# Where the first five projections of an attention block stand, which bank they write, and when the weights are prepared

## The chip, the cores and the metric

The kernel runs on one core of a Trainium2 chip. Its engines are TensorE (PE in the profile, with its weight loads as PEld), VectorE (DVE), ScalarE (ACT), GpSimd (POOL) and SyncE (SP); each takes its own instructions in program order and waits on semaphores for the others. The metric is the device time of one execution in microseconds (us), as the median of several runs.

## The reference, cut to what matters

The input `x` is 4 x 1024 x 128. Two blocks follow each other, each added to its input after a layer norm:

```python
y = layernorm(x)                              # heads: 16 of size 8
scores = einsum("bhtk,bhsk->bhts", y, y) / sqrt(8)
o = einsum("bhts,bsc->bhtc", softmax(scores), y)   # every head weighs all 128 channels
x = x + layernorm(o.reshape(b, t, 16 * 128) @ weight)       # weight: 2048 x 128
...
x = x + layernorm(gated_ffn(layernorm(x)))    # W_r, W_k, W_v: 128 x 128
```

The large product of every head's `o` (128 channels) with its 128 x 128 block of `weight` is what the kernel calls a projection. All outputs are float32.

## The kernel before, in words

**Steps and quads.** The work is cut into 128 steps: 8 rows of 512 query positions, times 16 heads. A step `j` is done in two quads, `k = 2j` and `2j + 1`; a quad is 4 blocks of 128 keys against 512 queries. Every engine runs its own loop over `k` from 0 to 256 and a few more, and what it does in iteration `k` is written out by hand:

- PE: `score(k)` (L554, four matmuls into `ps_s`), then `products(k - 4)` (L573 to L575, twelve matmuls into `ps_o`), then in some iterations `project(j)` (L589 to L591, twelve small matmuls).
- ScalarE: `weigh(k)` (L740), the exponential of `ps_s` into `e_f`; then the jobs on the weights; then `scale(j)` (L752), four instructions that read a projection out of PSUM and divide it by the sum of the softmax; then, in even quads, `take_o(j)` (L745), which reads the finished `ps_o` into `o_hi`.
- GpSimd: `cast(k)` (L411) issues a DMA that copies `e_f` into `e_hi` as float16.
- VectorE: `split_o(j)` (L1123, writes `o_neg`), `invert(j)` (L1129), `add(j)` (L1136, L1139), `split_quad(k - 2)` (L1117, the rest of the float16 copy, `e_lo`; it waits for the cast's DMA), then the jobs on the weights, then sums for the next batch (L978).
- SP: loads the operands of `score` for step `k / 2 + 4` (L317, L324) and some other transfers.

The main waits are these. `score(k)` waits for `weigh(k - 1)`, since `ps_s` is one buffer. `weigh(k)` waits for `split_quad(k - 4)`. `products(k)` waits for `split_quad(k)`, and in an even quad `k = 2j` also for `split_o(j - 2)`, which frees the half of `ps_o`. `project(j)` waits for `split_o(j)` and, as all projections write one bank `ps_r`, for `scale(j - 1)`.

**When a step is projected.** The function `step_at(k, lead)` says which step stands in quad `k`: the first `EARLY` steps stand one per quad in a row, the later ones one per two quads. `project` has lead 8, `scale` and `invert` 9, `add` 10. With `EARLY = 4`, steps 0 to 3 are projected in quads 12 to 15, step 4 in 16, step 5 in 18. Steps 0 to 3 are late because the weights have to be prepared first.

**Preparing the weights.** `square_weights` (ScalarE, L812, quad 5) squares and sums them; `weight_sum` (PE, L505, quad 6) adds over the partitions into `ps_x`; `keep_weight_sum` (ScalarE, L816, quad 6) copies that out; `weight_scale` (VectorE, L1095 to L1101, quad 7) makes a scale of it; `weights_high` (ScalarE, L759, quad 9) writes `w_hi`; `weights_low` (VectorE, L1107, quad 10) writes `w_lo`; `weights_neg` (ScalarE, L765, quad 10) writes `w_neg`. `project(0)` needs all three. The bank `ps_x` is otherwise used for transposes at the very start, from quad 20 on for the weights of the second block (`turn_ffn_weights`), and later for that block's matmuls.

Of the kernel before, what the change touches and what calls it, by code (L numbers as in the profile page):

```python
# [9 lines left out]
ACT = mybir.ActivationFunctionType  # L10
AX = mybir.AxisListType

P = 128
BANK = 512
# [5 lines left out]
LAG = 4  # L20
# [1 line left out]
EH_RING = 6  # L22
OP_RING = 4
O_RING = 4
EARLY = 4
ROUNDED = 2
SPAN = 42
FFN_NORM = 36
# [5 lines left out]
def sandwich(nc, x, weight, w_r, w_k, w_v, mu_r, mu_k, out):  # L34
    B, T, C = x.shape
# [21 lines left out]
    with ctx:  # L57
# [14 lines left out]
        ps_r = ctx.enter_context(nc.psum_tensor("ps_r", [P, BANK], F32))  # L72
# [133 lines left out]
        def ge(eng, s, value):  # L206

            if value > 0:
                eng.wait_ge(s, value)
# [28 lines left out]
        def next_batch(k):  # L238

            b = k // (2 * PER_ROW) + 1  # L240
            return (b, k % (2 * PER_ROW)) if b < B else (None, None)

        def step_at(k, lead):

# [215 lines left out]
        def _(pe):  # L460
# [74 lines left out]

            def turn_ffn_weights():
                pe.wait_ge(f_in, 80)
                pe.wait_ge(w_summed, 1)
                for i in range(3):
                    mm = nc.tensor.transpose(ps_x[:, i * P:(i + 1) * P], wf[:, i, :], ident[:])  # L540
                mm.then_inc(f_turned, 1)
# [37 lines left out]

            def project(j):  # L580
                pe.wait_ge(o_split, j + 1)
                ge(pe, scaled, j)
                if j == 0:
                    pe.wait_ge(w_based, H)
                    pe.wait_ge(w_split, 1)
                    pe.wait_ge(w_ready, 1)
                for i in range(RB):
                    dst, here = ps_r[:, i * P:(i + 1) * P], slice(i * P, (i + 1) * P)
                    nc.tensor.matmul(dst, o_hi[:, j % O_RING, here], w_hi[:, j % H, :], start=True, stop=False)  # L589
                    nc.tensor.matmul(dst, o_hi[:, j % O_RING, here], w_lo[:, j % H, :], start=False, stop=False)  # L590
                    mm = nc.tensor.matmul(dst, o_neg[:, j % O_RING, here], w_neg[:, j % H, :], start=False, stop=True)  # L591
                mm.then_inc(projected, 1)
# [28 lines left out]
            for k in range(LAST):  # L621
                if k == LAG + 1:
                    products(1, range(2))
                if k < QUADS:
                    score(k)
                if k == 0:
                    turn_y(0, 0)
                    turn_top(0)
                if k == 1:
                    turn_y(0, 1)  # L630
                    spread_top(0)
                if k == 2:
                    turn_shift(0)
                    first_operands(1)
                if k == LAG - 1:
                    products(0)
                if k == LAG + 1:
                    products(1, range(2, 4))
                if 2 <= k - LAG < QUADS:
                    products(k - LAG)  # L640
                if k == LAG + 2:
                    weight_sum()
                if k == 20:
                    turn_ffn_weights()
                j = step_at(k, LAG + 4)
                if j is not None and j < LAST_STEP:
                    project(j)
                for r, o in rows_at(k):
                    row_part(o, r)
                b, o = next_batch(k)  # L650
                if b is not None:
                    if o == PER_ROW + 9:
                        turn_y(b, 0)
                    if o == PER_ROW + 13:
                        turn_top(b)
                    if o == PER_ROW + 15:
                        spread_top(b)
                    if o == PER_ROW + 18:
                        turn_y(b, 1)
                    if o == PER_ROW + 21:  # L660
                        turn_shift(b)
# [58 lines left out]
        def _(act):  # L720
# [27 lines left out]
            def scale(j):  # L748
                act.wait_ge(den_ok, j + 1)
                ge(act, added, j - 1)  # L750
                for i in range(RB):
                    ins = nc.scalar.activation(part[:, j % 2, i, :], ps_r[:, i * P:(i + 1) * P], ACT.Identity,  # L752
                                               scale=rden[:, j % 2, i:i + 1])
                ins.then_inc(scaled, 1)

# [99 lines left out]
            for k in range(LAST):  # L855
                if k < QUADS:
                    weigh(k)
                if k == 0:
                    take_first_t(1)
                    take_y(0, 0)  # L860
                if k == 1:
                    take_y(0, 1)
                if k == 2:
                    take_shift(0)
                if k == 3:
                    take_first_s(1)
                    take_second_t()
                if k == 5:
                    square_weights()
                if k == 6:  # L870
                    keep_weight_sum()
                if k == 9:
                    weights_high()
                if k == 10:
                    weights_neg()
                if k == 20:
                    turn_in_ffn_weights()
                j = step_at(k, LAG + 5)
                if j is not None and j < LAST_STEP - 1:
                    scale(j)  # L880
                j = (k - LAG - 2) // 2
                if (k - LAG - 2) % 2 == 0 and 0 <= j < LAST_STEP:
                    take_o(j)
                for r, o in rows_at(k):
                    row_part(o, r)
                b, o = next_batch(k)
                if b is not None:
                    if o == PER_ROW + 6:
                        square_batch(b)
                    if o == PER_ROW + 10:  # L890
                        take_y(b, 0)
                    if o == PER_ROW + 20:
                        take_y(b, 1)
                    if o == PER_ROW + 22:
                        take_shift(b)
# [67 lines left out]
        def _(dve):  # L963
# [162 lines left out]
            def invert(j):  # L1126
                dve.wait_ge(projected, j + 1)
                ge(dve, scaled, j - 1)
                dve.reciprocal(rden[:, j % 2, :], ps_r[:, C - 1:BANK:C]).then_inc(den_ok, 1)  # L1129

            def add(j):
                r, h = j // H, j % H
# [110 lines left out]
            for k in range(LAST):  # L1243
                j = (k - LAG - 3) // 2
                if (k - LAG - 3) % 2 == 0 and 0 <= j < LAST_STEP:
                    split_o(j)
                j = step_at(k, LAG + 5)
                if j is not None and j < LAST_STEP:
                    invert(j)
                j = step_at(k, LAG + 6)  # L1250
                if j is not None and j < LAST_STEP - 1:
                    add(j)
                if 0 <= k - 2 < QUADS:
                    split_quad(k - 2)
                if k == 2:
                    round_quad(1)
                if k == 3:
                    weight_columns()
                    for h in range(H // 2):
                        weight_base(h)  # L1260
                if k in (4, 5):
                    for h in range(H // 4):
                        weight_base(H // 4 * (k - 2) + h)
                if k == 7:
                    weight_scale()
                if k == 10:
                    weights_low()
                for r, o in rows_at(k):
                    row_part(o, r)
                b, o = next_batch(k)  # L1270
                if b is not None:
                    if o in (12, 13, 17, 18):
                        first = 2 * (12, 13, 17, 18).index(o)
                        batch_sums(b, range(first, first + 2))
                    if o == 22:
                        batch_moments(b)
                    if o == 28:
                        batch_newton(b)
                    if o in (30, 31):
                        batch_normalize(b, range(4 * (o - 30), 4 * (o - 30) + 4))  # L1280
                    if o == PER_ROW + 2:
                        batch_split(b)
                    if o == PER_ROW + 12:
                        batch_squares(b)
                    if o == PER_ROW + 14:
                        batch_top(b)
                    if o == PER_ROW + 16:
                        batch_bound(b)
                    if o == PER_ROW + 17:
                        batch_shift(b)  # L1290
# [140 lines left out]
```

## Time and profile before

| what | value |
|---|---|
| median of 3 runs | 940.27 us (938.65 to 940.49) |
| the profiled execution | 939.03 us |
| its span, first to last instruction | 937.2 us |
| granted clock of TensorE, mean | 0.999 |
| busy share of the span: PE, PEld, DVE, ACT, POOL | 97%, 47%, 92%, 81%, 23% |

The table is read as one execution of the kernel: the rows and shares come from the profiled one, and the runs say how much the time moves from one to the next. Shares are averages over the whole span. The change touches quads 5 to 20, which lie in the first 90 us.

### The profile page before, as it was taken

What the parts mean: (1) busy time and instruction counts of PE and PEld (TensorE: products, weight loads), DVE (VectorE), ACT (ScalarE), POOL (GpSimd) and SP (SyncE); (2) the same over time, 40 slices, a digit from 0 to 9 for tenths busy, and PEclk for the clock granted to TensorE, in tenths of its full rate; (3) what the DMA queues carried; (4) which work ended last, traced back from release to release, by engine and by line L of the source; (5) the groups of instructions that cost most, each with busy time, mean ns of one, the idle gap of its engine ahead of it and who ended that gap; (6) DMA issues with size and microseconds to landing.
All of it is one profiled execution on the core that took longest, in us unless ns stands there. A gap on an engine that the chain in (4) does not pass through costs nothing.

```text
span 937.2 us, 17734 instructions
## 1 busy us (share of the span) xinstructions
PE 909.7 (97%) x6057; PEld 440.0 (47%) x6057; DVE 863.3 (92%) x1207; ACT 755.8 (81%) x1052; POOL 211.4 (23%) x344
## 2 busy tenths in 40 slices
PE   4989999999999999999999999999999999999995
PEld 2344444445544445444444454444454444544453
DVE  7989899999899999999989999999989998999977
ACT  7877878788788878888778878888878887788855
POOL 2111321221131413213122322222113131131110
PEclk9999999999999999999999999999999999999999
DMA  7999999999899998999889998899989998999830
GB/s 216 211 211 184 212 195 200 222 199 198 178 181 200 184 178 173 213 189 223 181 179 188 186 196 173 174 223 212 192 179 183 196 188 164 185 187 196 172 68 24
DMA packets 100618, 173.65 MB, mean 185 GB/s; under 512 B 21040, under 2 KB 63408, under 8 KB 100528
## 3 DMA queue, kind: packets, MB, share of 16 engines
q0 software_dynamic: 36576, 133.19, 74.0%
q1 hardware_dynamic: 63952, 39.32, 15.3%
q8 instruction: 49, 0.80, 0.3%
q14 instruction: 41, 0.34, 0.1%
HBM read 28.77 MB, written 10.49 MB: 42 GB/s over the span
## 4 chain that ended last, share of the span: by engine, by line
PE 92%; DVE 3%; issue 3%; ACT 1%; DMA 1%; POOL 0%; POOLq 0%; DVEq 0%; ACTq 0%
PE ps_o L573 25%; PE ps_o L574 23%; PE ps_o L575 23%; PE ps_s L554 9%; PE ps_r L589 3%; PE ps_r L590 3%; PE ps_r L591 3%; PE ps_x L606 1%; PE ps_x L616 1%; PE ps_x L612 1%; DMA e_hi<-e_f 1%; ACT part L752 0%; PE ps_x L475 0%; ACT e_f L740 0%; DMA xs<-in_L_attn_x_dram 0%
## 5 line engine op out<-in xcount | busy, mean ns | idle before, releaser
L1117 DVE TENSOR_TENSOR e_lo<-e_f,e_hi 128x2048 f16<-128x2048 f32 x256 | 584.7, 2284 | 37.3 <-DMA e_hi<-e_f 36.5
L740 ACT ACTIVATE e_f<-ps_s 128x2048 f32<-128x2048 f32 x256 | 481.1, 1879 | 150.8 <-PE ps_s L554 142.1
L573 PE MATMUL ps_o<-e_hi,y_hi 128*128 128x512 f16 x1024 | 391.1, 382 | 0.2 <-DVE o_neg L1123 0.2
L574 PE MATMUL ps_o<-e_lo,y_hi 128*128 128x512 f16 x1024 | 388.6, 379 | 0.0
L575 PE MATMUL ps_o<-e_hi,y_lo 128*128 128x512 f16 x1024 | 388.4, 379 | 0.0
L411 POOL DMA_DIRECT2D e_hi<-e_f x254 | 137.6, 542 | 675.4 <-ACT e_f L740 615.1
L573 PEld LDWEIGHTS ps_o<-e_hi,y_hi 128*128 128x128 f16 x1024 | 99.6, 97 | 149.1 <-issue 48.6
L575 PEld LDWEIGHTS ps_o<-e_hi,y_lo 128*128 128x128 f16 x1024 | 100.3, 98 | 121.3 <-issue 0.6
L752 ACT ACTIVATE part<-ps_r,rden 128x128 f32<-128x128 f32 x508 | 144.7, 374 | 10.1 <-DVE rden L1129 9.8
L574 PEld LDWEIGHTS ps_o<-e_lo,y_hi 128*128 128x128 f16 x1024 | 100.3, 98 | 91.2 <-issue 0.6
L554 PE MATMUL ps_s<-op_t,op_s 32*128 32x512 f16 x1024 | 102.6, 388 | 3.9 <-ACT e_f L740 3.5
L589 PE MATMUL ps_r<-w_hi,o_hi 128*128 128x128 f16 x508 | 91.6, 219 | 1.6 <-ACT part L752 1.6
L591 PE MATMUL ps_r<-w_neg,o_neg 128*128 128x128 f16 x508 | 91.6, 219 | 0.0
L590 PE MATMUL ps_r<-w_lo,o_hi 128*128 128x128 f16 x508 | 91.6, 219 | 0.0
L1139 DVE TENSOR_TENSOR acc<-acc,part 128x512 f32<-128x512 f32 x119 | 82.8, 696 | 9.1 <-ACT part L752 8.5
L1123 DVE SCALAR_TENSOR_TENSOR o_neg<-o_hi,ps_o 128x512 f16<-128x512 f16 x127 | 85.9, 676 | 4.4 <-ACT o_hi L745 4.4
L745 ACT ACTIVATE o_hi<-ps_o 128x512 f16<-128x512 f32 x127 | 75.4, 594 | 1.3 <-PE ps_o L575 1.3
L589 PEld LDWEIGHTS ps_r<-w_hi,o_hi 128*128 128x128 f16 x508 | 49.7, 98 | 17.9 <-issue 3.5
L554 PEld LDWEIGHTS ps_s<-op_t,op_s 32*128 32x128 f16 x1024 | 26.5, 91 | 66.6 <-issue 50.1
L590 PEld LDWEIGHTS ps_r<-w_lo,o_hi 128*128 128x128 f16 x508 | 49.7, 98 | 14.4
L591 PEld LDWEIGHTS ps_r<-w_neg,o_neg 128*128 128x128 f16 x508 | 49.7, 98 | 0.0
L1129 DVE RECIPROCAL rden<-ps_r 128x4 f32<-128x4 f32 x127 | 22.2, 175 | 5.1 <-PE ps_r L591 5.1
(228 smaller groups left out, 410.1 us busy)
## 6 DMA issues: line engine op xcount, KB each, us to landing
e_hi<-e_f POOLq DMA_DIRECT2D x254, 512.0 KB, 5.0
op_t<-scr_t SPq DMA_DIRECT2D x496, 32.0 KB, 3.7
op_s<-scr_s SPq DMA_DIRECT2D x496, 16.0 KB, 3.3
scr_s<-yT SPq DMA_DIRECT2D x12, 256.0 KB, 4.1
scr_t<-yT SPq DMA_DIRECT2D x12, 256.0 KB, 4.8
out_dram<-res SPq DMA_DIRECT2D x7, 256.0 KB, 4.5
xs<-in_L_attn_x_dram SPq DMA_DIRECT2D x3, 512.0 KB, 6.3
w_last<-in_L_attn_weight_dram SPq DMA_DIRECT2D x1, 1024.0 KB, 11.2
```

The lines of the kernel that those rows point to most:

```text
L411: nc.gpsimd.dma_start(flat(e_hi[:, ring]), flat(e_f[:, k % EF_RING])).then_inc(cast_in[ring], 16)
L554: mm = nc.tensor.matmul(ps_s[:, g, :], op_s[here, slot, q * P:(q + 1) * P], op_t[here, slot, :], start=True, stop=True)
L573: nc.tensor.matmul(dst, y_hi[:, b % 2, s, :], e_hi[:, ring, g, :], start=(q == 0 and g == 0), stop=False)
L574: nc.tensor.matmul(dst, y_hi[:, b % 2, s, :], e_lo[:, ring, g, :], start=False, stop=False)
L575: mm = nc.tensor.matmul(dst, y_lo[:, b % 2, s, :], e_hi[:, ring, g, :], start=False, stop=(q == 1 and g == 3))
L589: nc.tensor.matmul(dst, o_hi[:, j % O_RING, here], w_hi[:, j % H, :], start=True, stop=False)
L590: nc.tensor.matmul(dst, o_hi[:, j % O_RING, here], w_lo[:, j % H, :], start=False, stop=False)
L591: mm = nc.tensor.matmul(dst, o_neg[:, j % O_RING, here], w_neg[:, j % H, :], start=False, stop=True)
L740: nc.scalar.activation(e_f[:, k % EF_RING], ps_s[:], ACT.Exp, scale=1.0 / ROOT).then_inc(weighed, 1)
L752: ins = nc.scalar.activation(part[:, j % 2, i, :], ps_r[:, i * P:(i + 1) * P], ACT.Identity, scale=rden[:, j % 2, i:i + 1])
L1117: dve.tensor_tensor(flat(e_lo[:, ring]), flat(e_f[:, k % EF_RING]), flat(e_hi[:, ring]), ALU.subtract).then_inc(split, 1)
L1123: dve.scalar_tensor_tensor(out=o_neg[:, j % O_RING, :], in0=o_hi[:, j % O_RING, :], scalar=2.0 ** O_BITS, in1=ps_o[:, j % 2, :], op0=ALU.m ...
```

## The change

Projections of steps 0 to 4 now alternate between two banks: odd steps write `ps_x`, even ones `ps_r`, and `project(j)` for these steps waits for `scale(j - 2)` only. `EARLY` becomes 5, so steps 0 to 4 stand in quads 13 to 17 and step 5 in 18 as before; `scale` and `invert` follow in quads 14 to 18, `add` in 15 to 19. Squares, `weight_sum`, its copy, `weight_scale` and `weights_low` move one quad later, `weights_neg` two; `weights_high` stays in quad 9. `turn_ffn_weights` waits for `scale(3)`, the last reader of `ps_x` among them.

```diff
-EARLY = 4
+EARLY = 5
...
+        def projected_ps(j):
+
+            return ps_x if j < EARLY and j % 2 else ps_r
...
             def turn_ffn_weights():
                 pe.wait_ge(f_in, 80)
-                pe.wait_ge(w_summed, 1)
+                pe.wait_ge(scaled, EARLY - 1)
...
             def project(j):
                 pe.wait_ge(o_split, j + 1)
-                ge(pe, scaled, j)
+                ge(pe, scaled, j - 1 if j < EARLY else j)
...
-                    dst, here = ps_r[:, i * P:(i + 1) * P], slice(i * P, (i + 1) * P)
+                    dst, here = projected_ps(j)[:, i * P:(i + 1) * P], slice(i * P, (i + 1) * P)
...
-                if k == LAG + 2:
+                if k == LAG + 3:
                     weight_sum()
...
-                    ins = nc.scalar.activation(part[:, j % 2, i, :], ps_r[:, i * P:(i + 1) * P], ACT.Identity,
+                    ins = nc.scalar.activation(part[:, j % 2, i, :], projected_ps(j)[:, i * P:(i + 1) * P], ACT.Identity,
...
-                if k == 5:
+                if k == 6:
                     square_weights()
-                if k == 6:
+                if k == 7:
                     keep_weight_sum()
                 if k == 9:
                     weights_high()
-                if k == 10:
+                if k == 12:
                     weights_neg()
...
-                dve.reciprocal(rden[:, j % 2, :], ps_r[:, C - 1:BANK:C]).then_inc(den_ok, 1)
+                dve.reciprocal(rden[:, j % 2, :], projected_ps(j)[:, C - 1:BANK:C]).then_inc(den_ok, 1)
...
-                if k == 7:
+                if k == 8:
                     weight_scale()
-                if k == 10:
+                if k == 11:
                     weights_low()
```

## Rows read from the trace of the kernel before

**Rows 1.** Two stretches: length; busy PE, PEld, DVE, ACT, POOL; clock, DMA share, GB/s.
```profile
42.00:58.00 16.00, 14.40 (x95) 6.36 (x92) 15.97 (x16) 12.67 (x12) 2.63 (x5) 1.00 1.03 228
200.00:900.00 700.00, 700.00 (x4627) 338.26 (x4625) 656.08 (x857) 575.93 (x803) 165.78 (x258) 1.00 0.92 188
```

**Rows 2.** Waits of PE, 12 to 80 us: us in total, times, longest.
```profile
PE ps_r L589 <- ACT part L752: 1.6, 4, 0.4
```

**Rows 3.** Timeline of PE: start, duration, instruction [idle before, released by].
```profile
29.76 0.40 PE L554 MATMUL ps_s<-op_t,op_s 32*128 32x512 f16 x4 [0.67 <-ACT e_f L740]
...
36.35 0.40 PE L554 MATMUL ps_s<-op_t,op_s 32*128 32x512 f16 x4
...
39.38 0.40 PE L554 MATMUL ps_s<-op_t,op_s 32*128 32x512 f16 x4
...
49.54 0.40 PE L554 MATMUL ps_s<-op_t,op_s 32*128 32x512 f16 x4 [0.98 <-ACT e_f L740]
...
53.50 0.39 PE L554 MATMUL ps_s<-op_t,op_s 32*128 32x512 f16 x4
...
53.82 0.39 PE L573 MATMUL ps_o<-e_hi,y_hi 128*128 128x512 f16 x1
...
57.76 0.39 PE L554 MATMUL ps_s<-op_t,op_s 32*128 32x512 f16 x4
```

**Rows 4.** Timeline of ScalarE.
```profile
29.51 1.90 ACT L812 ACTIVATE w_neg<-w_raw 128x2048 f16<-128x2048 f32 x1
...
41.59 1.98 ACT L759 ACTIVATE w_hi<-xs,ws 128x2032 f16<-128x2032 f32 x1
43.48 1.87 ACT L740 ACTIVATE e_f<-ps_s 128x2048 f32<-128x2048 f32 x1
45.23 1.91 ACT L765 ACTIVATE w_neg<-w_hi 128x2048 f16<-128x2048 f16 x1
47.03 0.59 ACT L745 ACTIVATE o_hi<-ps_o 128x512 f16<-128x512 f32 x1
...
53.94 1.88 ACT L740 ACTIVATE e_f<-ps_s 128x2048 f32<-128x2048 f32 x1 [1.59 <-PE ps_s L554]
55.72 1.14 ACT L752 ACTIVATE part<-ps_r,rden 128x128 f32<-128x128 f32 x4
...
74.03 1.88 ACT L740 ACTIVATE e_f<-ps_s 128x2048 f32<-128x2048 f32 x1
...
77.72 1.88 ACT L740 ACTIVATE e_f<-ps_s 128x2048 f32<-128x2048 f32 x1 [1.33 <-PE ps_s L554]
```

**Rows 5.** Timeline of VectorE.
```profile
38.31 0.15 DVE L1095 TENSOR_SCALAR w_bits<-w_sum 128x1 f32<-128x1 f32 x1
...
39.75 2.29 DVE L1117 TENSOR_TENSOR e_lo<-e_f,e_hi 128x2048 f16<-128x2048 f32 x1
...
47.07 2.33 DVE L1107 SCALAR_TENSOR_TENSOR w_lo<-xs,ws,w_hi 128x2032 f16<-128x2032 f32 x1
49.32 0.68 DVE L1123 SCALAR_TENSOR_TENSOR o_neg<-o_hi,ps_o 128x512 f16<-128x512 f16 x1
49.92 4.49 DVE L1117 TENSOR_TENSOR e_lo<-e_f,e_hi 128x2048 f16<-128x2048 f32 x2
54.32 0.48 DVE L978 BATCH_NORM_STATS2 stats<-xs 128x6 f32<-128x128 f32 x2
```

**Rows 6.** Only the cast issued at 41.99 us, that of quad 9: its landing.
```profile
DMA to landing us min/median/max: 7.2/7.2/7.2
```

**Rows 7.** All casts of the kernel: their landing.
```profile
DMA to landing us min/median/max: 4.1/5.0/7.7
```

**Rows 8.** Timeline of SP's issues: start, duration of four together.
```profile
69.36 2.90 SPq L324 DMA_DIRECT2D op_t<-scr_t  x4
...
169.43 5.76 SPq L317 DMA_DIRECT2D op_s<-scr_s  x4
```

**Rows 9.** DMA issues of the page: size, median us from issue to landing.
```profile
op_t<-scr_t SPq DMA_DIRECT2D x496, 32.0 KB, 3.7
```

## The prediction

> **What bounds the kernel now.** I first asked where TensorE (PE) sets the pace. From 200 to 900 us it is busy 700.00 of 700.00 us at clock 1.00 [rows 1], so nothing that the change does among its quads can shorten that stretch; a microsecond won before it must arrive there unspent. The wins must come from the stretch in which PE still waits. The list of waits names four waits of `project` (L589) for ScalarE's `scale` (L752), 0.4 us each [rows 2]. Those idle times are counted from modelled ends of the matmul before, so I measured the loss by the rhythm instead. Write S(k) for the start of the score of quad k. A quad without a projection takes 39.38 - 36.35 = 3.03 us [rows 3]; one with a projection that does not wait takes 3.69 (exponentials at 74.03 and 77.72, [rows 4]). S(13) to S(14) takes 57.76 - 53.50 = 4.26 [rows 3]: 0.57 us lost, four times, 2.3 in all. One more stands in the rows: S(12) sat 0.98 us behind the exponential, and ScalarE shows why, `weights_high` (1.98) and `weights_neg` (1.91) stand around the exponential of quad 10 [rows 3, 4]. With the 2.3 that is about 3.3 us to be had up to S(19), of 937.
>
> Beside PE two other things are full here, and this decides the case. From 42 to 58 us VectorE (DVE) is busy 15.97 of 16.00 us and the DMA engines' share is 1.03 [rows 1]. VectorE's order there: the splits of quads 7 and 8, `weights_low` at 47.07, `split_o(2)` at 49.32, the splits of quads 9 and 10 from 49.92, then sums at 54.32 [rows 5]. None of these rows shows a wait for the cast's DMA, but the cast of quad 9, issued at 41.99, took 7.2 us to land [rows 6]: at 49.2. `weights_low` fills just that time.
>
> **The change part by part.** The working goes quad by quad; no instruction or DMA is added or dropped, and no DMA issue is moved.
>
> Squares, `weight_sum` and its copy, one quad later. Before, the square (1.90) stands ahead of the exponential of quad 6. After, that exponential starts 0.44 us behind its score (53.50 to 53.94, [rows 3, 4]): 29.76 + 0.44 = 30.20. An exponential holds ScalarE for 1.78 us (53.94 to 55.72, [rows 4]) and its result is out after 1.88. Then follow the square (1.90), `take_o(0)` (0.59 in its row, of which the next instruction overlaps 0.1 as it does with an exponential) and the exponential of quad 7, at 30.20 + 1.78 + 1.90 + 0.49 = 34.37, out at 36.25. S(8) comes at 36.3; it was 36.35 [rows 3]. Sum: 0. The wait is moved by a quad, and `weight_sum` hides in it.
>
> `weight_scale`, one quad later. It took 39.75 - 38.31 = 1.44 us ahead of the split of quad 6 and now stands behind it: 38.31 + 2.2 + 1.44 = 42.0 [rows 5]. `weights_high` waits for it: 42.0 instead of 41.59, so the exponential of quad 10 starts at 44.0 instead of 43.48 [rows 4] and S(11) = 44.0 + 1.88 + 0.1 = 46.0, half a us later than before. This is a new, small wait.
>
> `weights_neg` out of quad 10. ScalarE goes from that exponential (44.0 + 1.78 = 45.8) to `take_o(2)` and on to the exponential of quad 11 at 46.4, out at 48.3. S(12) = 46.0 + 3.03 = 49.0, was 49.54 [rows 3]. Quad 12 now has no projection: S(13) = 52.05. In quad 12 `weights_neg` (1.80: 45.23 to 47.03) stands ahead of `take_o(3)` and the exponential of quad 13: 49.45 + 1.78 + 1.80 + 0.5 = 53.5, out at 55.4. S(14) wants it at 52.05 + 3.69 = 55.75: hidden, with 0.3 us to spare. If that cover were gone, S(14) would wait as long as it is short.
>
> `weights_low` behind the split of quad 9. This costs. VectorE is done with `split_o(2)` at 47.07 + 0.60 = 47.7, and now meets the cast of quad 9, which lands at 49.2: 1.5 us idle. Then split 2.25 (51.45), `weights_low` 47.07 to 49.32 = 2.25 (53.7), split of quad 10 2.2 (55.9), sums 0.4 (56.3), `split_o(3)` 0.69 (57.0) [rows 5, 6]. Queued behind are the products of quad 10, which need `split_o(3)`; PE gets there at 55.75 + 0.32 = 56.1 [rows 3] and starts at 57.1. Stall: 1.0 us. The first projection itself, at the end of quad 13's products (52.05 + 3.03 = 55.1), finds `weights_low` (53.7) and `weights_neg` (53.1) done.
>
> A page of the Trainium skill would see it otherwise: "DMA: Bandwidth & Descriptors", section "Anatomy of one DMA — SWDGE (gpsimd) path", fits a DMA of GpSimd's queue as 2.0 us plus bytes over 436e3 per us. For the cast's 512 KB that is an estimate of 3.2 us, so the cast would be there at 45.2 and VectorE would not idle. The casts of this kernel take 4.1 to 7.7 us, median 5.0, and this one 7.2 [rows 6, 7]; the sum goes by the row.
>
> Two banks. From S(15) = 57.1 + 3.37 = 60.5 the quads 15 to 17 run without waiting for `scale`: `project(2)` needs `scale(0)`, not `scale(1)`. Is `scale(0)` in time? `invert(0)` stands on VectorE behind the split of quad 11 and two sums: 57.0 + 2.2 + 0.4 = 59.6. ScalarE waits for it from 58.0 on, and behind it wait `take_o(4)` and the exponential of quad 15, which is out at 59.7 + 1.0 + 0.5 + 1.9 = 63.1. S(16) comes at 60.5 + 3.69 = 64.2, so 1.1 us of cover hides it. S(17) = 67.9, S(18) = 71.6. In quad 18 `project(5)` falls back to the old rule and waits for `scale(4)` of the same quad: one 0.57 remains. S(19) = 71.6 + 3.69 + 0.57 = 75.9. Before, it was 77.72 - 0.44 = 77.3 [rows 4]. By then the same six projections are done in both kernels. `scale` and `invert` out of the second bank are not in the trace. Lower bound: the 1.14 us of [rows 4], as the instructions keep their shapes. Upper bound: twice that, of which ScalarE has 0.6 to spare in a quad (3.69 less 1.78, 1.0 and half a `take_o`, 0.3), so 0.4 to 0.5 for each of the steps 1 and 3, 0.9 in all. I take nothing, since the shape's own row is the nearest.
>
> **Sum**, as before less after: S(8) 36.35 - 36.3, nothing; S(11) half a us lost; S(12) 49.54 - 49.0 = 0.5 won; S(18), the first score with five projections done in both kernels, 73.6 (74.03 - 0.44, [rows 4]) - 71.6 = 2.0 won; S(19) 77.3 - 75.9 = 1.4, since the wait of `project(5)` takes 0.57 back. From there on both kernels have done the same work and PE has no wait to spend it in [rows 1], so 1.4 us reach the end. The profiled execution took 939.03 (span 937.2), so it would take 937.6; it lies 1.24 under the median of the runs, 940.27, and against that the forecast is **938.9**, a change of 0.15%. Under 0.2% (1.9 us) a measurement of this kernel can't tell from no change, so I forecast no change that shows.
>
> Bounds of the unknown: the cast of quad 9. With the shortest landing, 4.1 us [rows 7], VectorE never idles, the stall of 1.0 goes and the gain is 2.4. With the longest, 7.7, it is 0.9. I take 7.2, since the casts, loads and queue order just ahead of it stay as they are. The wait of `weights_high` is worth 0 to 0.5.
>
> **The rivals.** *The cover holds* (23%): the cast lands before 47.7 because the cast of quad 6 leaves 1.2 us earlier (its exponential starts at 30.20, not behind the square at 29.51 + 1.90, [rows 4]) and so empties the queue. The gain is 2.4, to 2.9 if `weights_high` doesn't wait either: 937.4 to 937.9. For it: the median landing of 5.0 [rows 7]. Against: DMA share 1.03 [rows 1]. The page named above gives this case too.
>
> *Nothing arrives* (17%): waits return in other clothes. VectorE's chain is 1 us later still (cast at 50.2), or ScalarE behind `invert(0)` uses up its 1.1 us. Each us of lateness costs a us of S(15). From a landing at 50.6 on nothing is left: 939.6 to 941.0. That the two banks free nothing, since `scale` is bound by VectorE anyhow, is in this case; against it speaks that VectorE keeps up with an unwaiting PE from 200 to 900 us, busy 656.08 of 700.00 [rows 1].
>
> *Slower* (12%, most of it past 0.2%): operand loads late. SP issues them back to back; those for the score of quad 20 are issued by 69.36 + 2.90 = 72.3 and land some 3.7 us later [rows 8, 9], at 76.0. S(20) moves from 80.3 to 78.9, so 2.9 us of cover are left. Four issues took 5.76 us elsewhere [rows 8]; if PE's earlier casts slow three such sets by 2.3 each, the load lands at 82.9 and S(20) loses 4.0: 942.9. It decides from a landing after 78.9.
>
> **How the numbers follow.** Forecast 48% (gain 0.7 to 2.0), cover 23%, nothing 17%, slower 12%. The range, 937.3 to 940.9, leaves out the slower tail and gains over 3 us. Faster by more than 0.2%: nearly all of the cover case and a third of the forecast's 48%, by the spread of the runs: 0.37. Slower by more than 0.2%: 0.10. The rest, 0.53, is the same. The forecast's own range is 938.2 to 939.6.
>
> **What would show it.** Right: no PE wait for `scale` in quads 14 to 17 and one in quad 18; VectorE idle for the cast's DMA just ahead of the split of quad 9; the products of quad 10 waiting for `o_neg` about 1 us; S(19) at 75.9. Wrong: no DVE wait at the split of quad 9 (then 2.4), a PE wait at S(14) or S(16) for the exponential, or at S(20) for operand loads.

## The result, and the profile after

| | before | after |
|---|---|---|
| median of 20 runs | 940.24 us (938.65 to 941.59) | 938.42 us (936.38 to 939.86) |
| ratio to before | | 0.998, 95% interval 0.9973 to 0.9986 |
| the profiled execution, its span | 939.03, 937.2 us | 938.51, 936.7 us |

The change makes the kernel 1.8 us faster, 0.2%; by the interval 1.3 to 2.5 us. The forecast was 1.4. The sum came out near, but what eats the rest of the gain is not what the forecast named. The forecast was also of no change that shows; the interval leaves 1 out, so this one does show.

In the code after, lines lie 4 further down from `projected_ps` on: `score` is L558, `project` L593, `weigh` L744, `scale` L756. First PE's waits from 12 to 85 us (us in total, times, longest), the view of [rows 2], of the changed kernel:

```profile
PE ps_s L558 <- ACT e_f L744: 2.8, 5, 0.9
PE ps_s L558 <- DMA op_t<-scr_t: 1.6, 2, 1.0
...
PE ps_r L593 <- ACT part L756: 0.4, 1, 0.4
```

The four waits for `scale` are one, as forecast. But `score` now waits twice for the load of its operands, a wait that the kernel before did not have. PE's timeline, against [rows 3], shows where:

```profile
36.47 0.40 PE L558 MATMUL ps_s<-op_t,op_s 32*128 32x512 f16 x4 [0.38 <-ACT e_f L744]
...
45.77 0.39 PE L558 MATMUL ps_s<-op_t,op_s 32*128 32x512 f16 x4 [0.16 <-ACT e_f L744]
...
56.22 0.39 PE L558 MATMUL ps_s<-op_t,op_s 32*128 32x512 f16 x4 [0.64 <-DMA op_t<-scr_t]
...
64.67 0.39 PE L558 MATMUL ps_s<-op_t,op_s 32*128 32x512 f16 x4 [1.00 <-DMA op_t<-scr_t]
...
75.56 0.22 PE L593 MATMUL ps_r<-w_hi,o_hi 128*128 128x128 f16 x1 [0.41 <-ACT part L756]
```

These are S(8), S(11), S(14), S(16) and the projection of step 5 in quad 18. ScalarE, against [rows 4]:

```profile
27.83 1.88 ACT L744 ACTIVATE e_f<-ps_s 128x2048 f32<-128x2048 f32 x1 [0.50 <-PE ps_s L558]
...
41.96 1.99 ACT L763 ACTIVATE w_hi<-xs,ws 128x2032 f16<-128x2032 f32 x1
43.86 1.86 ACT L744 ACTIVATE e_f<-ps_s 128x2048 f32<-128x2048 f32 x1
...
51.02 1.90 ACT L769 ACTIVATE w_neg<-w_hi 128x2048 f16<-128x2048 f16 x1
...
76.77 1.88 ACT L744 ACTIVATE e_f<-ps_s 128x2048 f32<-128x2048 f32 x1 [0.86 <-PE ps_s L558]
...
895.10 1.88 ACT L744 ACTIVATE e_f<-ps_s 128x2048 f32<-128x2048 f32 x1 [2.27 <-PE ps_s L558]
```

The first of these is the exponential of quad 5, the last but one that of quad 19, the last that of quad 255. The same first and last of the kernel before:

```profile
27.74 1.88 ACT L740 ACTIVATE e_f<-ps_s 128x2048 f32<-128x2048 f32 x1 [0.50 <-PE ps_s L554]
...
895.80 1.88 ACT L740 ACTIVATE e_f<-ps_s 128x2048 f32<-128x2048 f32 x1 [2.27 <-PE ps_s L554]
```

In the profiled executions the exponential of quad 5, ahead of which the change touches nothing, starts between 27.22 and 27.95 us, so all kernels below are compared by two distances: from the exponential of quad 5 to that of quad 19, and to that of quad 255. From quad 5 to 19 the kernel before takes 77.72 - 27.74 = 49.98 us and the changed one 76.77 - 27.83 = 48.94: 1.04 won. To quad 255 it is 868.06 and 867.27: 0.79 won. A profile is one execution and need not be a typical one: those of e1 and e2 took the longest time of all their runs, those of e7 and e10 the shortest. VectorE, against [rows 5]:

```profile
47.12 0.68 DVE L1127 SCALAR_TENSOR_TENSOR o_neg<-o_hi,ps_o 128x512 f16<-128x512 f16 x1
47.89 2.29 DVE L1121 TENSOR_TENSOR e_lo<-e_f,e_hi 128x2048 f16<-128x2048 f32 x1
50.10 2.33 DVE L1111 SCALAR_TENSOR_TENSOR w_lo<-xs,ws,w_hi 128x2032 f16<-128x2032 f32 x1
52.34 2.28 DVE L1121 TENSOR_TENSOR e_lo<-e_f,e_hi 128x2048 f16<-128x2048 f32 x1
54.55 0.48 DVE L982 BATCH_NORM_STATS2 stats<-xs 128x6 f32<-128x128 f32 x2
```

The split of quad 9 starts at 47.89, right behind `split_o(2)`: the 1.5 us of idling that the forecast put there are not in this trace. The cast of quad 9, issued at 42.12, landed at 47.8, sooner than the one of [rows 6]:

```profile
DMA to landing us min/median/max: 5.7/5.7/5.7
```

What comes later instead is SP. Its issues in the changed kernel (start, duration; L321 loads `op_s`, L328 `op_t`, in the order of steps 6, 7 and 8; L345 loads the next batch's input, L291 writes a constant):

```profile
34.58 5.32 SPq L321 DMA_DIRECT2D op_s<-scr_s  x4
39.94 3.06 SPq L328 DMA_DIRECT2D op_t<-scr_t  x4
43.04 0.45 SPq L345 DMA_DIRECT2D xs<-in_L_attn_x_dram  x1
43.53 3.94 SPq L321 DMA_DIRECT2D op_s<-scr_s  x4
47.52 4.96 SPq L328 DMA_DIRECT2D op_t<-scr_t  x4
52.52 0.46 SPq L291 DMA_DIRECT2D scr_s<-eighth  x1
53.02 3.75 SPq L321 DMA_DIRECT2D op_s<-scr_s  x4
56.81 3.27 SPq L328 DMA_DIRECT2D op_t<-scr_t  x4
```

SP never pauses here, and it did not in the kernel before. That kernel's rows for `op_s` of step 6 and `op_t` of steps 7 and 8, and then its S(16):

```profile
34.65 2.90 SPq L317 DMA_DIRECT2D op_s<-scr_s  x4
...
46.47 3.08 SPq L324 DMA_DIRECT2D op_t<-scr_t  x4
...
53.59 3.18 SPq L324 DMA_DIRECT2D op_t<-scr_t  x4
```

```profile
66.29 0.39 PE L554 MATMUL ps_s<-op_t,op_s 32*128 32x512 f16 x4
```

In the changed kernel the four `op_t` loads of step 7 are out by 52.5 and the last lands at 56.2, when S(14) can start; those of step 8 are out by 60.1, and S(16) waits until 64.67. In the kernel before, the same loads were out by 49.6 and 56.8 and had landed at 52.5 and 59.8, while S(14) and S(16) came at 57.76 and 66.29. So they had 5.2 and 6.5 us of cover, the time between a load's landing and the score that needs it. It shrank from both sides: without its waits PE would be there 2.2 and 2.6 us earlier, and SP is 2.9 and 3.3 us later. Two rows make SP late, `op_s` of step 6 with 5.32 us (2.90 before) and `op_t` of step 7 with 4.96 (3.08). Together they are 4.3 us longer, and other rows give 1.4 of it back.

### The profile page after: what moved, and what is told of

Same layout as the page of the kernel before. It is cut to its first block, busy times and chain, and to the rows that moved or that the text cites. A ratio compares the mean times of both kernels' runs of the same rounds, so it can differ in the third digit from the quotient of the medians.

```text
span 936.7 us, 17734 instructions
## 1 busy us (share of the span) xinstructions
PE 909.5 (97%) x6057; PEld 440.1 (47%) x6057; DVE 864.2 (92%) x1207; ACT 755.9 (81%) x1052; POOL 213.2 (23%) x344
## 4 chain that ended last, share of the span: by engine, by line
PE 90%; SPq 4%; DVE 2%; DMA 1%; ACT 1%; issue 1%; POOLq 0%; DVEq 0%; POOL 0%; ACTq 0%
PE ps_o L577 25%; PE ps_o L579 22%; PE ps_o L578 22%; PE ps_s L558 8%; PE ps_r L593 3%; PE ps_r L595 3%; PE ps_r L594 3%; SPq L321 2%; SPq L328 2%; PE ps_x L610 1%; PE ps_x L620 1%; PE ps_x L616 1%; DMA op_t<-scr_t 1%; ACT e_f L744 0%; DMA scr_s<-yT 0%
## 5 line engine op out<-in xcount | busy, mean ns | idle before, releaser
L744 ACT ACTIVATE e_f<-ps_s 128x2048 f32<-128x2048 f32 x256 | 481.3, 1880 | 145.6 <-PE ps_s L558 136.9
L756 ACT ACTIVATE part<-ps_r,rden 128x128 f32<-128x128 f32 x500 | 142.4, 374 | 14.3 <-DVE rden L1133 14.0
L558 PE MATMUL ps_s<-op_t,op_s 32*128 32x512 f16 x1024 | 102.5, 388 | 4.8 <-ACT e_f L744 2.8
L593 PE MATMUL ps_r<-w_hi,o_hi 128*128 128x128 f16 x500 | 90.2, 219 | 0.4 <-ACT part L756 0.4
L558 PEld LDWEIGHTS ps_s<-op_t,op_s 32*128 32x128 f16 x1024 | 26.4, 91 | 67.4 <-issue 49.2
L593 PEld LDWEIGHTS ps_r<-w_hi,o_hi 128*128 128x128 f16 x500 | 48.9, 98 | 15.4 <-issue 0.9
```

The costliest lines, as they stand in the source:

```text
L558: mm = nc.tensor.matmul(ps_s[:, g, :], op_s[here, slot, q * P:(q + 1) * P], op_t[here, slot, :], start=True, stop=True)
L744: nc.scalar.activation(e_f[:, k % EF_RING], ps_s[:], ACT.Exp, scale=1.0 / ROOT).then_inc(weighed, 1)
L756: ins = nc.scalar.activation(part[:, j % 2, i, :], projected_ps(j)[:, i * P:(i + 1) * P], ACT.Identity, scale=rden[:, j % 2, i:i + 1])
```

## The experiments

All ratios are to the kernel before, measured beside it; each kernel's distances from the exponential of quad 5 are from its one profile, and so is the time from the last exponential to the end of the span.

| kernel | ratio, 95% interval | to quad 19 | to quad 255 | then to the end |
|---|---|---|---|---|
| before | 1 | 49.98 | 868.06 | 41.4 |
| changed | 0.998, 0.9973 to 0.9986 | 48.94 | 867.27 | 41.6 |
| e1 banks only | 0.998, 0.9971 to 0.9988 | 48.39 | 866.47 | 43.3 |
| e2 moves only | 0.9998, 0.999 to 1.0007 | 52.06 | 870.14 | 41.6 |
| e3 constant later | 0.9983, 0.9973 to 0.9994 | 47.40 | 868.40 | 42.9 |
| e4 `weights_low` in 10 | 0.9985, 0.9976 to 0.9994 | 48.28 | 867.28 | 41.5 |
| e5 step 5 too | 0.9983, 0.9974 to 0.9992 | 47.52 | 866.91 | 42.9 |
| e6 loads by GpSimd | 0.9995, 0.9983 to 1.0007 | 48.16 | 866.80 | 43.0 |
| e7 pad, before | 1.0004, 0.9995 to 1.0012 | 50.25 | 868.33 | 41.4 |
| e8 pad, changed | 0.9994, 0.9985 to 1.0002 | 49.13 | 870.26 | 41.6 |
| e9 constant by GpSimd | 0.9972, 0.9961 to 0.9982 | 46.80 | 865.02 | 42.9 |
| e10 banks, four waits | 0.9977, 0.9966 to 0.9988 | 47.90 | 865.98 | 41.4 |
| e11 changed again | one execution, 937.82 us | 48.72 | 867.04 | 41.6 |
| e12 as e10 and e9 | 0.9979, 0.997 to 0.9988 | 47.73 | 866.51 | 42.5 |

The theory after the result: the two banks remove waits for `scale`; the moves let PE start the projecting quads earlier; and what is won beyond some 1.7 us is spent where SP's operand loads, or the casts, are not there yet. The rivals: the forecast's own (VectorE idles for the cast of quad 9), and that the banks free nothing.

**e1**, the bank without the moves.

```diff
-EARLY = 5
+EARLY = 4
...
-                if k == 12:
+                if k == 10:
                     weights_neg()
```

and likewise the squares, the sum, the scale and `weights_low` back in their old quads.

> Only the second bank: EARLY stays 4, the weights are prepared where they were before. Theory of late operand loads (the two banks remove waits for scale; the squeeze then meets operand loads that SP issues too late): here the quads start no earlier than before up to S(14), the loads keep their cover, three of four waits of 0.57 us go, so 1.7 us faster than before (ratio 0.9982). Theory that scale is bound by VectorE anyhow and the banks free nothing: 0 to 0.3 us. Theory of the prediction: 1.7 us.

Measured: 938.39 against 939.91 us. PE's waits from 50 to 85 us are one for `scale` and 0.3 us for `split_o(2)`, none for a load:

```profile
PE ps_r L593 <- ACT part L756: 0.4, 1, 0.4
PE ps_o L577 <- DVE o_neg L1127: 0.3, 1, 0.3
```

1.59 us are won up to quad 19, and all 1.59 are still there at quad 255 (868.06 - 866.47). That the banks free nothing is refuted. The Trainium skill's page "Perfetto Trace Analysis", section "Optimizing Tensor Performance", asks for this, that groups of matmuls take turns among PSUM banks so that one group's evacuation overlaps the next group's matmuls; the trace agrees, with 1.59 us for three waits removed, 0.53 each.

**e2**, the moves without the bank.

```diff
-            return ps_x if j < EARLY and j % 2 else ps_r
+            return ps_r
...
-                ge(pe, scaled, j - 1 if j < EARLY else j)
+                ge(pe, scaled, j)
```

> Only the moves: EARLY 5, weights prepared later as in the changed kernel, but all projections write one bank with the old wait for scale. Late loads: S(13) at 51.8 as in the changed kernel, S(14) at 56.2 after an operand load, then a wait of 0.57 in each of five quads, which swallows the second late load; S(19) near 77.5, so no change from before (within 0.4 us). Theory of the prediction without late loads: 1.4 less 4 x 0.57 plus 1.0, near 0.1 to 0.9 us slower or no change. If the moves alone give 1 us or more, the banks are not what pays.

Measured: 940.29 against 939.91 us, no change, as expected. The profile took another way there: no load is late, S(14) comes at 55.40, and S(19) at 79.12, not near 77.5 (this execution took 941.04 us). Here, for once, the forecast's stall is to be seen. VectorE waits 2.03 us for the cast of quad 9, and `split_o(3)` comes 1.64 us too late for PE. VectorE's timeline, then PE's waits from 50 to 85 us:

```profile
46.86 0.68 DVE L1127 SCALAR_TENSOR_TENSOR o_neg<-o_hi,ps_o 128x512 f16<-128x512 f16 x1
49.57 2.29 DVE L1121 TENSOR_TENSOR e_lo<-e_f,e_hi 128x2048 f16<-128x2048 f32 x1 [2.03 <-DMA e_hi<-e_f]
51.78 2.33 DVE L1111 SCALAR_TENSOR_TENSOR w_lo<-xs,ws,w_hi 128x2032 f16<-128x2032 f32 x1
```

```profile
PE ps_r L593 <- ACT part L756: 2.8, 5, 1.1
PE ps_o L577 <- DVE o_neg L1127: 1.6, 1, 1.6
```

The cast landed after 7.8 us, and SP's loads of step 6 took 3.29 and 3.24 us: on time. In the changed kernel it was the other way round, 5.7 us and 5.32. In each of these two profiles one of the two was late.

**e3**, the changed kernel with SP's constant written later.

```diff
-                if k in (8, 10, 12):
-                    keep_eighth((k - 6) // 2)
+                if k in (22, 24, 26):
+                    keep_eighth((k - 20) // 2)
```

> The changed kernel, with SP's three writes of the constant (256 KB each, in quads 8, 10 and 12) put to quads 22, 24 and 26. Late loads: the operand loads for the scores of quads 16 and later go out some 0.5 to 2 us earlier, the wait of 1.0 us at S(16) goes, that of 0.64 at S(14) stays (nothing was taken from ahead of it): 0.6 to 1.2 us faster than the changed kernel, 2.4 to 3.0 faster than before (ratio about 0.997). Theory that the cast of quad 9 and VectorE set the pace: no difference from the changed kernel (ratio 0.998).

Measured: 938.39 against 939.91, no better than the changed kernel. Up to quad 19 its profile is 1.5 us ahead of that, more than expected: neither S(14) nor S(16) waits for a load, though nothing was taken from ahead of S(14)'s. Then all of it is lost. PE's waits from 85 to 200 us:

```profile
PE ps_s L558 <- DMA op_t<-scr_t: 2.5, 3, 1.3
```

These are S(34), S(42) and S(52), at 125, 153 and 189 us, behind the writes that were moved to quads 22 to 26. A late load moved is not a late load removed: in this execution SP had no room for the writes in that stretch either.

**e4**, the changed kernel with `weights_low` back in quad 10.

```diff
-                if k == 11:
+                if k == 10:
                     weights_low()
```

> The changed kernel, with weights_low back in quad 10, ahead of the split of quad 9. Theory of the prediction: VectorE no longer idles for the cast of quad 9, the products of quad 10 start up to 1.0 us earlier, 0 to 1.0 us faster than the changed kernel. Theory of late loads: the split of quad 9 comes 2.2 us later but is still there for its products at 52.2, S(14) waits for the operand load as before: no difference from the changed kernel, within 0.3 us (ratio 0.998).

Measured: 938.54 us, 0.9985, no difference that shows. In its profile neither S(14) nor S(16) waits for a load, but the products of quad 8 wait 0.85 us for `split_o(2)`, behind `weights_low`. So `weights_low` in quad 10 brings a wait for VectorE that neither profile of the changed kernel has. That S(14) finds its load there was not expected; it was out by 50.2, some 2 us earlier than in the changed kernel, with nothing changed on SP.

**e5**, the changed kernel with step 5 in the second bank too.

```diff
-            return ps_x if j < EARLY and j % 2 else ps_r
+            return ps_x if j <= EARLY and j % 2 else ps_r
...
-                ge(pe, scaled, j - 1 if j < EARLY else j)
+                ge(pe, scaled, j - 1 if j <= EARLY else j)
```

(`turn_ffn_weights` then waits for `scale(5)`.)

> The changed kernel, with the projection of step 5 in the second bank too, waiting for scale(3) instead of scale(4). By the rhythm the one wait left, 0.57 us in quad 18, goes: S(19) 0.57 us earlier. If operand loads are what limits the squeeze, part of it is lost to a later load: 0 to 0.57 us faster than the changed kernel. If not, 0.57 (ratio to before near 0.9975).

Measured: 938.85 against 940.45, 0.9983: no more than the changed kernel. The wait in quad 18 is gone, and its profile is 1.4 us ahead of the changed kernel's at quad 19 but only 0.4 at quad 255. PE's waits from 27 to 900 us:

```profile
PE ps_s L558 <- ACT e_f L744: 1.9, 4, 0.7
PE ps_o L577 <- DVE o_neg L1127: 1.1, 2, 0.8
PE ps_s L558 <- DMA op_t<-scr_t: 0.6, 2, 0.3
```

Of these, 0.30 us for a load (at 105 us) and 0.78 for VectorE (at 404 us) come behind quad 19. Up to quad 17 e5 is the changed kernel itself, and here neither S(14) nor S(16) waits for a load: the last `op_t` lands 0.9 us ahead of each.

**e6**, the changed kernel with the `op_s` loads of steps 7 to 16 issued by GpSimd.

```diff
+            def pool_load_s(j):
+                pool.wait_ge(scored, 2 * (j - OP_RING + 1))
...
+                for g in range(4):
+                    nc.gpsimd.dma_start(*op_s_load(j, g)).then_inc(pool_in[j % OP_RING], 16)
...
                 if ROUNDED <= k < QUADS:
                     cast(k)
+                if k % 2 == 0 and k // 2 + 3 < STEPS and by_pool(k // 2 + 3):
+                    pool_load_s(k // 2 + 3)
```

> The changed kernel, with the four op_s loads of steps 7 to 16 issued by GpSimd in place of SP, so that SP has half as many issues in the stretch from 42 to 105 us. Late operand loads as the cause: the waits of 0.64 and 1.00 us at S(14) and S(16) go, the products of quad 10 wait for split_o(3) by up to 1 us instead, S(19) at 74.6 to 75.6 against 76.3; 0.7 to 1.7 us faster than the changed kernel, ratio to before 0.9965 to 0.9975. Theory that the loads are late for the DMA engines' sake and not for SP's: the same bytes move, so no difference from the changed kernel. Against: the loads share a queue with the casts and could hold these up.

Measured: 939.16 us (936.97 to 943.08), 0.9995. In the profile the last `op_t` of steps 7 and 8 lands 4.8 and 7.6 us ahead of S(14) and S(16), no load is late, and the products of quad 10 wait 0.64 us for `split_o(3)`, as expected. But VectorE now waits for the casts of quads 10, 12 and 14 (0.60, 0.48 and 0.27 us), which share GpSimd's queue with the loads, and the runs scatter more than those of any other kernel. The ratio is not the expected 0.9965 to 0.9975. So the same bytes come in time when SP has half the issues, in this one profile, and this way of relieving SP does not pay.

**e7** and **e8**, a dose: four tiny issues more on SP ahead of the loads of step 7, in the kernel before and in the changed one.

```diff
+                if k == 6:
+                    for i in range(4):
+                        sp.dma_start(pad[i:i + 1, 0:64], eighth[i:i + 1, 0:64]).then_inc(padded, 16)
```

> The kernel before, with four more issues of SP (128 bytes each, some 0.4 us of SP's time each, 1.7 together) ahead of the operand loads of step 7. Late loads: before, these have some 4 us of cover at S(14) and S(16), so nothing changes (within 0.3 us). If SP's queue already set the pace before, 1 to 1.7 us slower.

> The same four issues in the changed kernel. Late loads: there the cover at S(14) and S(16) is gone, so all of it arrives: 1.2 to 1.7 us slower than the changed kernel, near the time of before (ratio 0.9995 to 1.0). Theory of the prediction (cover of 2.9 us for the loads): no difference from the changed kernel.

Measured: before, 941.0 against 940.45 us, no change that shows (1.0004); changed, 939.75 us, 0.9994, where the changed kernel alone has 0.998. By the two intervals the loss of the changed kernel lies between 0.3 and 2.3 us, with 1.3 in the middle; that of the kernel before, between -0.5 and 1.1. So the runs alone do not tell the two apart. In the traces, no load is waited for in the kernel before; in the changed one PE waits from 50 to 200 us (lines lie 7 further down here)

```profile
PE ps_s L565 <- DMA op_t<-scr_t: 3.6, 2, 1.9
PE ps_r L600 <- ACT part L763: 0.4, 1, 0.4
```

1.7 of it at S(14), the other 1.9 at S(52), at 190 us. But S(16) no longer waits, so up to quad 19 the four issues cost 0.2 us in the changed kernel (49.13 - 48.94) and 0.3 in the kernel before (50.25 - 49.98): not what was expected. The difference comes later: to quad 255 they cost 3.0 and 0.3. SP makes no pause over 0.5 us between the four issues and S(52), so the late load there can be what is left of them, but with one profile each this is not shown. What the traces do show is how little cover is left: in the changed kernel without the four issues the last `op_t` of steps 7 to 33 lands 0 to 6 us ahead of its score, in the kernel before 5 to 13.

**e9**, e5 with the constant taken off SP for good.

```diff
-                if k in (8, 10, 12):
-                    keep_eighth((k - 6) // 2)
...
+                if k in (19, 21, 23):
+                    nc.gpsimd.dma_start(scr_s[(k - 17) // 2][:, 3, :], eighth[:]).then_inc(scr_rest, 16)
```

> e5 (the changed kernel with step 5 in the second bank too), with the three writes of the constant taken off SP and issued by GpSimd in quads 19, 21 and 23. Late operand loads from SP's queue: SP saves 2 us of issues for good, the waits for op_t up to 200 us go; the gain at S(20), some 2.9 us in e3 and e5, reaches 890 us but for a VectorE wait of up to 0.9: 2.0 to 2.9 us faster than before, ratio 0.997 to 0.998. If the loads are late for the DMA engines' sake, the same bytes make the same delay: ratio 0.9983 as in e5.

Measured: 937.05 against 940.05 us, 0.9972. PE's waits from 27 to 900 us are now these alone, and none of them is new:

```profile
PE ps_s L558 <- ACT e_f L744: 1.9, 4, 0.7
```

3.18 us are won up to quad 19 and 3.04 of them kept to quad 255. The same writes, issued by SP in nearly the same quads, made loads late in e3; in these two profiles, then, it is SP's issues and not the bytes that make the difference. Its profile is the best of all in this, and its ratio the lowest; its interval (0.9961 to 0.9982) still overlaps those of the changed kernel and of e5, so that it beats the changed kernel is likely and not shown.

**e10**, e1 with the last wait gone as well; no weight is prepared later.

```diff
-                ge(pe, scaled, j - 1 if j < EARLY else j)
+                ge(pe, scaled, j - 1 if j <= EARLY else j)
```

> e1 (only the second bank, EARLY 4, weights as before) with the last of the four waits gone too: project(4) may follow scale(2), since step 3 wrote the other bank. By the rhythm S(19) is 4 x 0.57 = 2.3 us earlier than before, 0.57 earlier than in e1; the operand loads have their full cover at S(14) and 2 us at S(20). 1.9 to 2.3 us faster than before, ratio 0.9975 to 0.998. If a second limit (VectorE between 400 and 425 us, or SP) takes all above 1.7 us: the same as e1, ratio 0.998.

Measured: 937.95 against 940.05, 0.9977; 2.08 us won up to quad 19 and 2.08 kept. Without any of the moves this is as good as the changed kernel, and by e9 and e10 some 1.7 us is no limit to what can be kept.

**e11**, the changed kernel once more.

> The changed kernel once more, for a second profile. Late loads with an issue time that varies: the waits for op_t at S(14) and S(16) differ from 0.64 and 1.00 us, by up to 1 us either way, and the products of quad 10 wait for split_o(3) where S(14) doesn't wait. If the waits are the same to 0.1 us, the lateness is set by the program and not by how long SP's issues happen to take.

Measured: 937.82 us. S(14) does not wait for a load in this one, S(16) does:

```profile
63.99 0.40 PE L558 MATMUL ps_s<-op_t,op_s 32*128 32x512 f16 x4 [1.10 <-DMA op_t<-scr_t]
```

The loads of step 6 took 4.93 us again. The products of quad 10 wait for nothing although S(14) doesn't either, against the last part of the expectation: the cast of quad 9 landed in 5.4 us. So the waits are not set by the program alone: S(14) waited in one of these two profiles and S(16) in both, and in e5, the same up to quad 17, neither did.

**e12**, e10 with the constant by GpSimd as in e9.

> e10 with the constant's writes by GpSimd as in e9. Here the loads are not late, so taking issues off SP should change nothing up to S(20): same as e10 within 0.3 us. If it is slower, the constant's writes cost the casts that share GpSimd's queue.

Measured: 937.98 us, 0.9979, as e10. Where the loads are not late, taking issues off SP brings nothing, as expected. Its profile is 0.5 us behind that of e10 at quad 255, with two more waits for VectorE past quad 19 (0.18 and 0.34 us).

## Why the prediction was right, and where it was wrong

The forecast of 938.9 us, 1.4 faster, holds against 938.42, and the chance went to the right side of a narrow line: 0.2% was the border between two of its cases. Point by point:

- *The wait for `scale` costs 0.57 us, four times, and one is left.* Right. e1 gives three of them (1.59 in the trace, expected 1.7), e10 four (2.08, expected 2.3).
- *Squares: nothing won, S(8) at 36.3.* Right: 36.47, with 0.38 us of wait for the exponential.
- *`weight_scale`: `weights_high` at 42.0, S(11) half a us late at 46.0.* Right in kind: 41.96 and 45.77, which is 0.3 later than the 45.47 of the kernel before.
- *`weights_neg` in quad 12 is hidden.* Right: it runs at 51.02, and nothing of PE waits for the exponential of quad 13.
- *VectorE idles 1.5 us for the cast of quad 9 and the products of quad 10 stall by 1.0.* Wrong for the changed kernel: the step that failed is "I take 7.2, since the casts, loads and queue order just ahead of it stay as they are". The cast landed in 5.7 and 5.4 us in the two profiles, and VectorE went straight on. One of the forecast's own signs of being wrong, no wait of VectorE at the split of quad 9, is there. In e2 the stall was there, larger than forecast (2.03 and 1.64), with a landing of 7.8. The rival *the cover holds* had the landing right (47.8 against its 47.7), but its gain of 2.4 us did not come, for the loads. Its reason is not shown: the cast of quad 6 does leave 1.1 us earlier, at 32.47 instead of 33.56, but so it does in e2, at 32.14. Why this cast takes from 5.4 to 7.8 us stays open.
- *Operand loads have cover.* Wrong: the rival of late loads looked at S(20) only, by 72.3 + 3.7 against 78.9; there the last load lands 2.5 us ahead, close to its 2.9. The late ones were S(14) and S(16), 0.64 and 1.00 us. These 1.64 us stood against the 1.0 of the stall that did not come: two errors, of opposite sign, and so S(19) came at 76.32 where 75.9 was forecast. That is luck. The place could have been seen: in the kernel before the loads of step 7 had landed at 52.5, against the forecast's own S(14) at 55.75, which is 3.2 us of cover, and the row of 5.76 us for four issues instead of 2.90 [rows 8] says that one such row takes 2.9 of them.
- *What is won up to S(19) reaches the end.* Right for e1 and e10, to 0.1 us, and nearly for e9; the changed kernel's two profiles hand back some 0.2 us each past quad 19. Not right for e3, e4, e5 and e8, which handed back 2.9, 0.9, 1.3 and 3.0 us, mostly to loads and VectorE, nor for e6 and e12, with 0.6 and 0.7.
- *Under 0.2% a measurement can't tell from no change.* Wrong: with 20 runs of each kernel the interval is 1.3 to 2.5 us.
- *The fit of the Trainium skill.* By its page "DMA: Bandwidth & Descriptors", section "Anatomy of one DMA — SWDGE (gpsimd) path", the cast would take 3.2 us, an estimate. In the profiles of all kernels here the cast of quad 9 took 5.4 to 7.8 us.

What stays open: why SP's loads of step 6 take some 2 us longer in most of the kernels with the moves (5.32, 5.04, 4.76 and 4.93 us for `op_s`, or 4.93, 4.80 and 4.84 for `op_t`) and not in e2 and e6, nor in any kernel without the moves. Long rows are not peculiar to the moves, though: e10 has one of 5.07 us a step later, for `op_s` of step 7, and no load is late there. The moves issue the cast of quad 6 a us earlier, into DMA engines whose share is 1.05 from 30 to 36 us before and 1.07 after; that this is the cause was not tested. Also, the two profiles of the changed kernel show only 0.8 and 1.0 us won to quad 255, its runs 1.8; six of the 20 runs took 936.4 to 936.9 and may be executions without late loads, but no profile of one is at hand. So the account by quads is that of two executions, and that the runs' 1.8 lies near the forecast's 1.4 does not bear out its sum.

## What to carry to other kernels

A wait removed from the busiest engine can bring the next queue to its limit: before counting it, list for each transfer in the stretch when it lands and when it is needed, and subtract. Where a transfer queue shows no pause, as SP's here, that cover is all the room there is, even where nobody waits for the queue yet, and moving its work later moved the wait (e3). Test the parts alone: here the second bank by itself brought as much as the bank and six moved jobs together.

## What the runs showed of the hardware that was not expected

TensorE's clock in the last stretch differs between executions of one kernel. After the last projections PE waits often for VectorE and ScalarE. In some executions the granted clock then stays at 1.00 until PE has done its last matmul; in others it falls to 0.50 (from the 2.4 to the 1.2 GHz level) while PE still has matmuls to do. Stretches of 2 us in e1, then in the kernel before (columns as in [rows 1]):

```profile
922.00:924.00 2.00, 0.88 (x4) 0.40 (x4) 1.35 (x6) 1.26 (x4) 0.00 (x0) 1.00 0.01 4
924.00:926.00 2.00, 0.96 (x2) 0.84 (x3) 1.18 (x3) 1.93 (x5) 0.00 (x0) 0.61 0.00 0
926.00:928.00 2.00, 2.00 (x9) 1.76 (x8) 1.18 (x3) 1.19 (x3) 0.00 (x0) 0.50 0.00 0
```

```profile
924.00:926.00 2.00, 0.87 (x4) 0.40 (x4) 1.09 (x4) 1.26 (x5) 0.00 (x0) 1.00 0.01 4
926.00:928.00 2.00, 1.24 (x7) 0.95 (x7) 1.51 (x4) 1.94 (x7) 0.00 (x0) 1.00 0.00 0
928.00:930.00 2.00, 1.97 (x14) 1.68 (x14) 1.28 (x4) 1.94 (x6) 0.00 (x0) 1.00 0.08 24
```

PE is busy 0.88 of 2 us ahead of the fall in e1, and 0.87 in the stretch of the kernel before in which nothing falls. From the last exponential to the end it is 41.4 to 41.6 us in the eight profiles in which the clock stays, and 42.5 to 43.3 in the six in which it falls (last column of the table); the mean clock of the first is 0.997 or more, of the others 0.996 or less. The runs divide in the same way: the 10 executions of the changed kernel with a mean clock of 0.997 or more took 937.4 us on the mean, the other 10 took 938.9; of the 70 executions of the kernel before that ran beside e1 to e8, 33 took 939.4 and 37 took 940.9. By variance that is 73% of the scatter of the kernel before and 44% of that of the changed one. At like clock the change is worth 2.0 us in either group. It also means that a single profile's end can't be compared to better than 2 us, which is why the table goes by the exponentials.

One issue of SP for a load of 16 KB can hold its queue for 2.5 us. The loads of step 6 in the changed kernel, ns of one (least, median, most):

```profile
L321 SPq DMA_DIRECT2D op_s<-scr_s x4: 688/985/2530, 34.6 to 37.4; - x4
```
